# GNN kernel: PE's order of the degree search changed, `out` begun with rows of b2, units added by accumulating DMA, messages three units earlier

### Which function is being tuned?

```python
h = relu(layernorm(x))
q, k, v = h[src] @ Wq, h[dst] @ Wk, h[dst] @ Wv          # per edge, 4 heads
e = exp(clip(sum_per_head(q * k), -10, 10))
att = e / (segment_sum(e, src)[src] + 1e-8)
x = x + segment_sum(att * v, src)
h = relu(layernorm(x))
def sage(h): return mean_over_edges(h[src] -> dst) @ Wl + b + h @ Wr
x = x + sage2(relu(sage1(h)))                            # W1l,b1,W1r then W2l,b2,W2r
```

### What does the change do?

The order of `find` in the first stage changes on PE and VectorE. `out` is no longer written with x1 in the second stage: in the first stage the units from 24 on are filled with rows of b2, the bias matmul is left out for those units, x1 + y is kept, and each kept or last unit is added to `out` by an accumulating indirect DMA with 128 rows of 512 floats. The edge batches start beside unit 21 instead of 24, 30 batches are gathered ahead instead of 27, the ring of x1 tiles is 12 deep instead of 6, and ScalarE no longer copies the kept units.

```diff
-NX = 6
-AHEAD = 27
+NX = 12
+X_AHEAD = 8
+AHEAD = 30
+EDGE_FROM = DIRECT - 3
# SyncE, first stage, in the loop of rounds c
+                for u in range(begun, min(DIRECT + (UNITS + 1 - DIRECT) * (c + 1) // ROUNDS, UNITS + 1)):
+                    sp.dma_start(unit_of(out, u), unit_rows(b2all, u)).then_inc(s_out, 16)
+                    begun = u + 1
# SyncE, second stage
-                sp.dma_start(out_chunks[c - 1] if c else out_t, chunk_rows(xb[c % NB], c)).then_inc(stored[c % NB], 16)
# SyncE, third stage: gone
-            def load_kept_total(t):
...
-            def load_last_total(f):
...
-                if f == 0:
-                    sp.wait_ge(scattered, 3 * 64 * ROUNDS)
-                    load_last_total(0)
...
# GpSimd, third stage
-            for t in range(KEPT):
-                pool.wait_ge(totals_in[t % NB], 16 * (t // NB + 1))
-                if t == 0:
-                    pool.wait_ge(y_kept, KEPT)
-                G_.tensor_tensor(total_k[t % NB], total_k[t % NB], slots[:, t, :], ALU.add).then_inc(merged, 1)
+            out8 = out.rearrange("(n r) w -> n (r w)", r=R8)
+            def add(u, of, s):
+                pool.indirect_dma_start(out=out8, out_offset=bass.IndirectOffsetOnAxis(ap=unit_row[:, u:u + 1], axis=0),
+                                        in_=of, in_offset=None, compute_op=ALU.add).then_inc(s, 16)
+            pool.wait_ge(scattered, 64 * (OUT + ROUNDS))
+            for f in range(LAST):
+                s = DIRECT + KEPT + f
+                pool.wait_ge(y_read, s + 1)
+                after_waits()
+                add(s, xa[s % NX].rearrange("p r d -> p (r d)"), last_out[s % NX])
+                for t in range(2 * f, min(2 * f + 2, KEPT)):
+                    add(DIRECT + t, slots[:, t, :], kept_out)
# VectorE, first stage: find(i) in three parts, ahead of h_ready
                 statistics(pair, 2 * TILES)
+                find(i - FIND_FROM, range(0, 3))
                 compare(i)
+                find(i - FIND_FROM, range(3, 5))
                 if i:
                     scores(i - 1)
+                find(i - FIND_FROM, range(5, FIND_TILES))
...
-                if 0 <= i - FIND_FROM < FINDS:
-                    find(i - FIND_FROM)
# PE, first stage
             for i in range(ROUNDS):
+                if 0 < i <= HIST_ROUNDS:
+                    build_hist(i - 1)
+                if 0 <= i - FIND_FROM < FINDS:
+                    find(i - FIND_FROM)
                 pe.wait_ge(h_ready, i + 1)
...
-                if 0 < i <= HIST_ROUNDS:
-                    build_hist(i - 1)
-                if 0 <= i - FIND_FROM < FINDS:
-                    find(i - FIND_FROM)
# PE, third stage
-                    T.matmul(to, ones3[:], b2rows[:].rearrange("p a d -> p (a d)"), start=True, stop=False)
+                direct = s < DIRECT
+                if q == 0 and direct:
+                    T.matmul(to, ones3[:], b2rows[:].rearrange("p a d -> p (a d)"), start=True, stop=False)
...
+            for s in range(ALL):
+                for q in range(2):
+                    node_transposes(s, q)
+                    layers_behind(node_group(s, q))      # times_w1 of group g-1, second layer of g-2
+                e = s - EDGE_FROM
+                if 0 <= e < ROUNDS:
+                    edge_transposes(e)
+                    layers_behind(edge_group(e))
+                if 0 < e <= ROUNDS:
+                    sum_messages(e - 1)
```

More of the change, by code:

```diff
@@ L116, in gnn_kernel @@
         lane = sb("lane", [P, 2])
+        unit_row = sb("unit_row", [P, UNITS + 1], i32)
         cnt = sb("cnt", [P, ROUNDS, TILES])
@@ L157, in gnn_kernel @@
         loT = free[:, at:at + P].bitcast(bf16).rearrange("p (a w) -> p a w", a=2)
-        assert at + P <= ROUNDS * TILES * D
+        at += P
+        b2w = free[:, at:at + D]
+        at += D
+        b2all = free[:, at:at + R8 * D]
+        assert at + R8 * D <= ROUNDS * TILES * D
         key_row = two(sb, "key_row", [P, TILES * P])
@@ L193, in gnn_kernel @@
         zn = sb("zn", [P, ROWS, HEADS])
-        area = sb("area", [P, (NX + 2 * NB + NB + 3) * R8 * D])
-        assert NB * ROWS * (D + W) <= (NX + 2 * NB + NB + 3) * R8 * D
+        area = sb("area", [P, (NX + 2 * NB) * R8 * D])
+        assert NB * ROWS * (D + W) <= (NX + 2 * NB) * R8 * D
         xb = [area[:, n * ROWS * D:(n + 1) * ROWS * D].rearrange("p (r d) -> p r d", d=D) for n in range(NB)]
@@ L202, in gnn_kernel @@
         cat = [area[:, (NX + 2 * n) * HALF:(NX + 2 * n + 2) * HALF].rearrange("p (r e d) -> p r e d", e=2, d=D) for n in range(NB)]
-        total_k = [area[:, (NX + 2 * NB + n) * HALF:(NX + 2 * NB + n + 1) * HALF] for n in range(NB)]
-        total_l = [area[:, (NX + 3 * NB + n) * HALF:(NX + 3 * NB + n + 1) * HALF].rearrange("p (r d) -> p r d", d=D) for n in range(3)]
         bank = pb("bank", [P, 8, 512])
@@ L244, in gnn_kernel @@
         direct_out = [sem(f"direct_stored{n}") for n in range(NX)]
-        cat_ready, y_read, y_kept, msg_ready = sem("cat_ready"), sem("y_read"), sem("y_kept"), sem("messages_ready")
+        cat_ready, y_read, msg_ready = sem("cat_ready"), sem("y_read"), sem("messages_ready")
         catT_done, catT_copied, g_done, g_ready, w2_done = sem("catT_done"), sem("catT_copied"), sem("g_done"), sem("g_ready"), sem("w2_done")
-        totals_in, last_in = ring(sem, "kept_totals_in"), [sem(f"last_totals_in{n}") for n in range(3)]
-        merged = sem("kept_merged")
-        kept_out, last_out = ring(sem, "kept_stored"), [sem(f"last_stored{n}") for n in range(3)]
+        kept_out = sem("kept_added")
+        last_out = [sem(f"last_added{n}") for n in range(NX)]
         def chunk_of(t):
@@ L276, in node_group, with edge_group, edges_beside @@
         def node_group(s, q):
[L277 to L284, removed]
+            return 2 * s + min(max(s - EDGE_FROM, 0), ROUNDS) + q
+        def edge_group(e):
+            return 2 * (EDGE_FROM + e) + e + 2
+        def edges_beside(s):
+            return s - EDGE_FROM if 0 <= s - EDGE_FROM < ROUNDS else None
         def key_row_of(b):
@@ L307, in _ @@
                            (b1c[:, :], b1.rearrange("(p a) -> p a", a=1)),
-                           (b2f[:, :], b2.rearrange("(a n) -> a n", a=1).broadcast_to([3, D]))):
+                           (b2f[:, :], b2.rearrange("(a n) -> a n", a=1).broadcast_to([3, D])),
+                           (b2w, b2.rearrange("(a n) -> a n", a=1).broadcast_to([P, D]))):
                 sp.dma_start(to, of).then_inc(s_w, 16)
@@ L329, in load_lo_row @@
                 sp.dma_start(lo_row[r % 2], row.broadcast_to([P, w])).then_inc(lo_row_in[r % 2], 16)
+            sp.dma_start(out[N:TABLE, :].rearrange("(p r) w -> p (r w)", p=P), zeros[:, 0:(TABLE - N) * D // P]).then_inc(s_out, 16)
+            sp.wait_ge(s_b2all, 1)
+            begun = DIRECT
             for c in range(ROUNDS):
@@ L335, in _ @@
                     load_lo_row(c - FIND_FROM + 1)
-            sp.dma_start(out[N:TABLE, :].rearrange("(p r) w -> p (r w)", p=P), zeros[:, 0:(TABLE - N) * D // P]).then_inc(s_zo, 16)
+                for u in range(begun, min(DIRECT + (UNITS + 1 - DIRECT) * (c + 1) // ROUNDS, UNITS + 1)):
+                    sp.dma_start(unit_of(out, u), unit_rows(b2all, u)).then_inc(s_out, 16)
+                    begun = u + 1
+            assert begun == UNITS + 1
             x_chunks, x_t = chunk_of(x)
@@ L340, in _ @@
             x1_chunks, x1_t = chunk_of(x1_dram)
-            out_chunks, out_t = chunk_of(out)
             def chunk_rows(tile, c):
@@ L365, in _ @@
                 sp.dma_start(x1_chunks[c - 1] if c else x1_t, chunk_rows(xb[c % NB], c)).then_inc(stored[c % NB], 16)
-                sp.dma_start(out_chunks[c - 1] if c else out_t, chunk_rows(xb[c % NB], c)).then_inc(stored[c % NB], 16)
             for n in range(NB):
-                sp.wait_ge(stored[n], 32 * len(range(n, ROUNDS, NB)))
+                sp.wait_ge(stored[n], 16 * len(range(n, ROUNDS, NB)))
             def load_x1(s):
@@ L373, in load_x1 @@
                         sp.wait_ge(direct_out[s % NX], 16 * (s // NX))
+                    elif s - NX < DIRECT + KEPT:
+                        sp.wait_ge(y_read, s - NX + 1)
                     else:
-                        sp.wait_ge(cat_ready, s - NX + 1)
+                        sp.wait_ge(last_out[s % NX], 16 * ((s - NX - DIRECT - KEPT) // NX + 1))
                 sp.dma_start(unit_rows(xa[s % NX], s).rearrange("p r d -> p (r d)"), unit_of(x1_dram, s)).then_inc(x1_in[s % NX], 16)
@@ L390, in store_direct @@
                 sp.dma_start(unit_of(out, s), xa[s % NX].rearrange("p r d -> p (r d)")).then_inc(direct_out[s % NX], 16)
-            for s in range(4):
+            for s in range(X_AHEAD):
                 load_x1(s)
@@ L397, in _ @@
             sp.wait_ge(same_done, OUT)
[L398 to L401, removed]
+            for e in range(2):
+                load_key_row(e)
+            for s in range(ALL):
```

(177 more changed lines are left out.)

16 lines of the change are left out of this document (5 added, 11 removed).

### What does the profiler show before the change?

One profiled execution on the slowest core, in us unless ns is written; L12 is line 12 of the kernel. 1 busy time (PEld: TensorE's weight loads), 2 busy tenths in 40 slices (PEclk: granted clock), 3 DMA queues, 4 the chain that ended last, 5 costly groups with the idle time before them and its releaser, 6 DMA issues. The chain is left out here.

```text
span 2587.2 us, 29006 instructions
## 1 busy us (share of the span) xinstructions
PE 1591.2 (62%) x8238; PEld 1247.3 (48%) x8238; DVE 1316.3 (51%) x5333; ACT 739.4 (29%) x1866; POOL 1816.8 (70%) x1436
## 2 busy tenths in 40 slices
PE   2477756666655653333333333478999898984776
PEld 2365544444444443332333333355776676763554
DVE  4376445555555546555655556355443434331553
ACT  2345421111111102221222222244554434431333
POOL 6788787777777736788888887674667777766233
PEclk9777667777777775555555555799999889886878
DMA  8844333433333336977777776455555444543777
GB/s 274 279 79 75 73 62 71 80 73 70 68 68 68 76 76 166 265 204 194 215 197 193 210 196 156 102 148 145 101 103 91 83 79 86 90 82 52 237 242 244
DMA packets 319506, 347.73 MB, mean 134 GB/s; under 512 B 211532, under 2 KB 215890, under 8 KB 319350
## 3 DMA queue, kind: packets, MB, share of 16 engines
q1 hardware_dynamic: 195046, 274.16, 32.4%
q0 software_dynamic: 109760, 45.85, 18.8%
q10 hardware_dynamic: 14544, 25.90, 4.2%
HBM read 194.74 MB, written 151.03 MB: 134 GB/s over the span
## 5 line engine op out<-in xcount | busy, mean ns | idle before, releaser
L993 PE MATMUL bank<-h_e,same 128*128 128x64 f32 x1960 | 354.6, 361 | 433.0 <-DVE same L645 432.5
L993 PEld LDWEIGHTS bank<-h_e,same 128*128 128x128 f32 x1960 | 342.6, 273 | 440.9 <-ACT h_e L929 440.3
L486 POOL DMA_INDIRECT got<-in_x,x_rows x352 | 355.0, 1008 | 116.5 <-issue 102.1
L497 POOL DMA_INDIRECT out<-sums,dst_row x196 | 318.5, 1625 | 167.4 <-issue 68.8
L497 POOL DMA_INDIRECT att_sums<-sums,sum_row x196 | 314.7, 1606 | 128.9 <-ACT sums L866 75.6
L497 POOL DMA_INDIRECT agg_sums<-sums,dst_row x196 | 316.5, 1615 | 78.3 <-issue 59.8
L1090 PE MATMUL bank<-catT,w 128*128 128x512 f32 x490 | 281.2, 658 | 33.0 <-ACT catT L948 32.9
L1044 PE MATMUL bank<-ident,gT 128*128 128x128 f32 x196 | 51.2, 411 | 348.0 <-DVE gT L678 348.0
L948 ACT COPY catT<-bank 128x512 f32<-128x512 f32 x245 | 143.1, 584 | 420.0 <-PE bank L1072 417.4
L1107 PEld LDWEIGHTS bank<-w2r,gT 128*128 128x128 f32 x1568 | 221.1, 211 | 81.1 <-issue 81.1
L486 POOL DMA_INDIRECT got<-att_sums,src_key x196 | 211.8, 1081 | 62.0 <-issue 56.4
(11 more groups left out here) (126 smaller groups left out, 2775.6 us busy)
## 6 DMA issues: line engine op xcount, KB each, us to landing
att_sums<-work SPq DMA_DIRECT2D x49, 552.5 KB, 20.3
area<-att_sums SPq DMA_DIRECT2D x48, 544.0 KB, 6.7
agg_sums<-work SPq DMA_DIRECT2D x49, 520.0 KB, 3.0
key_row<-key_dram ACTq DMA_DIRECT2D x98, 256.0 KB, 4.0
area<-x_dram SPq DMA_DIRECT2D x97, 256.0 KB, 4.8
area<-agg_sums SPq DMA_DIRECT2D x97, 256.0 KB, 4.7
out<-area SPq DMA_DIRECT2D x97, 256.0 KB, 4.6
area<-in_x SPq DMA_DIRECT2D x48, 512.0 KB, 5.4
```

Source lines behind the costliest of these rows:

```text
L486: pool.indirect_dma_start(out=to, out_offset=None, in_=table, in_offset=bass.IndirectOffsetOnAxis(ap=row, axis=0)).then_inc(s, 16)
L497: pool.indirect_dma_start(out=table, out_offset=bass.IndirectOffsetOnAxis(ap=row_of(j), axis=0), in_=values[:, j, :], in_offset=None, comp ...
L993: ins = T.matmul(to[:, i * width:(i + 1) * width], same[b % 2][:, pieces(j) + i * P:pieces(j) + (i + 1) * P], values[:, j, :], start=(j == ...
```

### How fast was the old version?

| what | value |
|---|---|
| median of three runs | 2596.71 us (2596.49 to 2600.18) |
| the profiled execution: its own time, its span | 2589.04 us, 2587.2 us |
| busy: PE, VectorE, ScalarE, GpSimd | 62%, 51%, 29%, 70% |
| mean granted TensorE clock | 0.736 |
| 600 to 1000 us: PE busy, granted clock | 235.3 of 400 us, 0.76 then 0.70 |
| 1020 to 1600 us (second stage), GpSimd: scatters into `agg_sums`; gathers from `att_sums` | x173, 1618 ns each; x175, 1092 ns each |
| 1800 to 2000 us: PE busy, granted clock | 194.0 of 200 us, 0.97 |
| 2400 to 2500 us: PE busy, DMA share | 76.0 of 100 us, 0.77 |
| 2500 to 2588 us: PE busy, DMA share | 61.1 of 88 us, 0.74 |

### What did the forecast say?

Each stage was given another limit: GpSimd's instructions in the first and second, PE and the wait for rows of `out` in the third. Terms 85 + 15 + 80 = 180 us less gave 2417 us, range 2365 to 2500.

### What happened to the run time?

Change in run time: -7.5%.

The changed kernel takes 2400.57 us at the median of four runs (2398.5 to 2406.31), beside 2596.6 us for the kernel before; the ratio is 0.9248 (95% interval 0.9228 to 0.9268). The profiled execution took 2400.65 us, with a span of 2398.9 us.

The account below looks back on a forecast made before the run.

Parts of the forecast that it names:

- two terms of together 45 us: Third stage: 30 us for leaving out the bias matmul in 74 units, 15 us for starting messages three units earlier.
- First stage, forecast 85 us: Search rounds: with the search first, GpSimd sets the round, about 17.9 us instead of about 22; at most 115 us, 85 taken.
- Second stage, forecast 15 us: GpSimd all but full; without stores to `out` its instructions may shorten from 1.09 and 1.62 us to 1.04 and 1.57.
- Third stage, forecast 80 us: Third stage: 35 us for waits on rows of `out`, 30 for the bias matmul, 15 for earlier messages.
- PE is 91% busy beside the messages: Third stage: PE 91% busy beside the messages, but only 55 of 100 us where the messages end.
- the 30 us forecast for leaving it out: Third stage: without the bias matmul of 0.4 to 0.48 us, 74 units save 30 us.
- the 15 us for beginning earlier: Third stage: starting messages three units earlier leaves more of the tail at PE's pace, 15 us.
- units of over 6 us: Third stage: 74 adds on GpSimd take 140 us, which fits beside 25 units of over 6 us.
- The wait for rows of `out`, forecast 35 us: Where the messages end, VectorE waits 54.9 us for rows of `out`; accumulating adds need no read, so about 35 go.
- The adds, forecast as hidden beside 25 units: Third stage: 74 adds on GpSimd at 1.56 us and a gap take 140 us, fitting beside 25 units.
- The strongest way to the other side: Adds of 256 KB cost by bytes, 74 take about 950 us, kernel ends near 3200 us; chance of slower 0.07.

### Why the prediction held in the whole, and where its steps failed

The forecast was 2417 us, 180 us less; measured were 2400.57 us, 196 us less. The main cause of the outcome is that the change takes waits out of two queues, GpSimd's and SyncE's. With the new order of the degree search alone the kernel before took 71 us less, because GpSimd no longer waits for sums in the search rounds. With GpSimd's wait for its own gathers put back one round earlier the changed kernel took 39 us more. Behind the last message the load, add and store of the 49 kept units and the wait in front of all such loads held the kernel before by 72 us (with both left out it took 2518.88 us beside 2590.37); in their place stands one stream of adds, of which 49 cost 45 us. One more part, a new order on VectorE in the third stage, shows in the traces and was not run alone.

That the total came within 16 us is in part luck. In the third stage two terms of together 45 us measured nothing, and what made up for them, the later wait for gathers, the round trips and VectorE's order, had no term.

*First stage, forecast 85 us.* The mechanism was right: the search was worked behind the round's matmuls and in front of VectorE's next batch, and moved ahead it leaves GpSimd to set the round, at the predicted 17.9 us (17.5 to 18.5 in the trace). The size was off. The round before was put at 22 us, and this over 28 rounds; the starts of the scatters show 20.45 us, and only in some 20 of the 28, since x gathered ahead carried the first ones. 20.45 less 18.0 us over the 17 or so of them that gather, and three last rounds without gathers (54 us before, 30 after), make about 66 us. The traces show 64, the new order alone 71 by the medians.

*Second stage, forecast 15 us.* It took 8 us less; the dropped stores to `out` were not tried alone. The forecast had both kinds of GpSimd's instructions shorten. Over the whole stage the mean of a gather fell from 1.081 to 1.032 us and that of a scatter rose from 1.615 to 1.642 us, about 4 us less for 196 of each, and the medians hardly moved.

*Third stage, forecast 80 us; it gave 116 us.* The failed step is "PE is 91% busy beside the messages", read as PE setting the pace. With the matmul that adds b2 put back for all units the kernel took 2402.29 us, no more than the changed kernel within some 7 us: the 30 us forecast for leaving it out were not there. With the messages begun at unit 24 again it took 2402.52 us: nor were the 15 us for beginning earlier. What was missed is a wait of 43.9 us on GpSimd, for gathers that it had only just issued; with this wait put back one round earlier the changed kernel took 2439.94 us, 39 us more. GpSimd was 72% busy beside the messages and still the limit, because the gaps between its instructions and its waits come on top, and because ScalarE waited for its scatters to land (68.5 us before, 100.7 after).

*The pace of the units, at which the forecast left "units of over 6 us".* This spacing was not PE's own. VectorE began the next unit, stopped in its middle for PE's result of an earlier one (69.0 us in 24 direct units), and PE then stopped for the unit that VectorE had not finished (33.8 us). With the output added behind the preparation of the next unit PE's wait is gone and the direct units are 4.80 us apart instead of 6.46. GpSimd waited 34.9 us for the first message's sums in the kernel before and doesn't in the changed one, though it has 12 more gathers ahead of it; this stretch is 15 us shorter.

*The wait for rows of `out`, forecast 35 us.* Once the round trips behind it in SyncE's queue were gone as well, it measured 37 us, the size that was forecast; alone it moved the end by 12 us. So the number holds only together with a term that the forecast didn't have, the round trips of the kept units (35 us). The last units 8 us apart in the kernel before, where units without such trips took 6.5 us, were the sign.

*The adds, forecast as hidden beside 25 units.* The size of one was right: 1.554 us for 128 rows of 2 KB, 1.86 us from start to start, 138 us for 74. That they fit beside the units was not: the last units now come 4.3 us apart until the adds begin, and 5.6 us, three adds, apart once the adds must free their tiles. With the 49 adds of the kept units left out the kernel took 2355.78 us, 45 us less. The adds are the end of the changed kernel.

The strongest way to the other side, an add that costs GpSimd by its bytes, is refuted by that 1.554 us: a scatter of 32 KB takes 1.574 us at the median.

The Trainium skill's page "DMA: Bandwidth & Descriptors", section "SWDGE vs HWDGE vs iDMA", has per-element accumulation tied to DMAs that GpSimd issues. The traces agree as far as they go: all 74 adds are on GpSimd's queue, the one that already set the pace. The Trainium skill's page "Perfetto Trace Analysis", section "Per-instruction lifecycle: what the profiler-reported window actually captures", says that the data movement of a DMA lies outside the instruction's window. The trace agrees: an add's instruction is 1.55 us, and its data lands 4.8 to 8.2 us after issue.

Three things stay open. What VectorE's new order is worth was not tried apart: the last units were 6.49 us apart without round trips and are 4.3 us apart in the changed kernel before the adds begin, so it may hold more than the 15 us ahead of the first message, and it was one of several things changed there (x1 is also loaded further ahead, though the rows of the direct units before show no wait for x1). The 12 gathers moved ahead of the first message were not tried apart either. And behind the last message the 16 DMA engines are full as well (a share of 1.03): whether GpSimd's issue or the transfers would be the limit if the other were faster was not separated.

### What carries over to other kernels?

An engine's busy share doesn't tell who sets the pace: put the starts of one recurring instruction side by side, and compare their spacing with the queue's own sum of instructions, gaps and waits. Two engines that each wait for the other in every unit (69 and 34 us here) may have an instruction in the wrong place in one engine's order. A queue that waits for what it has just issued should wait one round later; here one line was worth 39 us. Where two waits stand one behind the other in one in-order queue, taking the first away moves little (12 us), and both together give all (72 us).

### What did the runs show of the hardware?

- An accumulating indirect DMA of 128 rows occupies GpSimd as long for 2 KB a row as for 256 B a row: 1.554 and 1.574 us at the median. A gather of 128 rows of 256 B takes 0.98 us. Where nothing else holds GpSimd, a gap of 0.30 us stands behind each.
- While 74 such adds of 256 KB ran, the software queue's transfers took 82.6% of the 16 DMA engines from 2250 to 2399 us, by an estimate 1.7 us of all 16 for an add (0.826 x 149 / 74); its line reads packets, MB and that share:

```profile
q0 software_dynamic: 10943, 19.47, 82.6%
```

- Leaving 20 us or more of small matmuls out of PE's stream changed nothing in the time that the runs could show, and the mean granted clock of the profiled execution was 0.757 without them and 0.759 with them.
